# Last attention: heads divided in the step of their value products, links of routing and norms spread between long operations

## The edit

- DVE divides the heads of duo s-3 at the end of step s instead of at the start of step s+1, and reads the logits and ranks there.
- The links of choosing, norms, placing and of the norms for the attention itself become four generators; one link of each is issued between long operations, and six rounds more at the end of an odd step or of one that begins a part of the norm coming back. `BACK_LINKS` begins part 5 in step 4 instead of 5, and the links of a part run on into the next step.
- A quad's norm has 15 parts instead of 16 (the square of the difference and its factor are one operation).
- PE ranks quad g in step 2g + 10 after the logits, instead of at the end of step 2g + 9.
- POOL adds rows that came back after it has made `based` and issued the next four gathers (in step 4 before, as it was); sends begin in step 11 instead of 10.

```diff
@@ -2085,7 +2085,7 @@
 BACK_BY_POOL = 6
 BACK_PARTS = [range(0, 1), range(1, 2), range(2, 3), range(3, 4), range(4, 6), range(6, 8), range(8, 12), range(12, 16)]
 BACK_AT = {2: [3], 3: [4, 5], 4: [6, 7], 5: [8], 6: [9, 10], 7: [11], 8: [12], 9: [13], 10: [14], 11: [15]}
-BACK_LINKS = {2: 3, 3: 4, 5: 5, 7: 6, 11: 7}
+BACK_LINKS = {2: 3, 3: 4, 4: 5, 7: 6, 11: 7}
 
 
 def attention_into_experts(core, d, out):
@@ -2261,13 +2261,17 @@
 
                 pool.wait_ge(core.cleared, 2 * CLEARS * DMA_INC)
                 pool.wait_ge(const_ready, 1)
-                for s in range(STEPS_ALL):
-                    c = s - 3
+                def add_backs(s):
                     duos = [duo for duo in BACK_AT.get(s, []) if duo >= BACK_BY_POOL]
                     if duos:
                         pool.wait_ge(back_both, BACK_BY_POOL)
                     for duo in duos:
                         add_back(duo)
+
+                for s in range(STEPS_ALL):
+                    c = s - 3
+                    if s == 4:
+                        add_backs(s)
                     if inside(c):
                         if c >= 2:
                             pool.wait_ge(added, c - 1)
@@ -2276,9 +2280,12 @@
                                                 ALU.add).then_inc(based_ready, 1)
                         if BACK_AHEAD + c < DUOS:
                             bring_back(BACK_AHEAD + c)
-                    if s >= 10:
-                        g, k = (s - 10) // 2, s % 2
+                    if s != 4:
+                        add_backs(s)
+                    if s >= 11:
+                        g, k = (s - 11) // 2, (s - 11) % 2
                         d.send(core, pool, g, k, 2 * g + 1)
+                d.send(core, pool, 4, 1, 9)
                 d.send(core, pool, 5, 0, None)
                 d.send(core, pool, 5, 1, 11)
                 d.send(core, pool, 6, 0, None)
...
+                    for part in range(CHOOSE_PARTS):
+                        choose_part(g, part)
+                        yield
+                    tally_first(g)
+                    yield
+                    tally_second(g)
+                    yield
 
                 def take_logits(n, tiles, at, bank):
                     dve.wait_ge(logits_made, n + 1)
+                    ins.then_inc(slot_link, 1)
+
                 def take_ranks(g, late):
                     dve.wait_ge(ranked, g + 1)
-                    settled()
+                    dve.wait_ge(slot_link, slottings[0])
                     nc.vector.tensor_tensor(d.ranks[:], rank_of(late), w["route_region"][:].unsqueeze(1).to_broadcast([P, QUAD, EXPERTS]),
                                             ALU.add).then_inc(rank_taken, 1)
 
-                def place(g):
+                PLACE_PARTS = 3
+
+                def places_of(g):
                     one_hot = d.one_hot[g % 2]
                     dve.wait_ge(rank_taken, g + 1)
-                    mark(nc.vector.tensor_tensor(d.placed[:], one_hot[:], d.ranks[:].unsqueeze(1).to_broadcast([P, 2, QUAD, EXPERTS]),
-                                                 ALU.mult))
-                    settled()
-                    mark(nc.vector.tensor_reduce(d.pos[:].rearrange("p k t -> p (k t)"), d.placed[:].rearrange("p k t e -> p (k t) e"),
-                                                 AX, ALU.add))
-                    settled()
+                    slotting(nc.vector.tensor_tensor(d.placed[:], one_hot[:], d.ranks[:].unsqueeze(1).to_broadcast([P, 2, QUAD, EXPERTS]),
+                                                     ALU.mult))
+                    yield
+                    dve.wait_ge(slot_link, slottings[0])
+                    slotting(nc.vector.tensor_reduce(d.pos[:].rearrange("p k t -> p (k t)"), d.placed[:].rearrange("p k t e -> p (k t) e"),
+                                                     AX, ALU.add))
+                    yield
+                    dve.wait_ge(slot_link, slottings[0])
                     nc.vector.tensor_copy(d.slot[:, :, QUAD * g:QUAD * g + QUAD], d.pos[:]).then_inc(d.slotted, 1)
+                    yield
+
+                def place(g):
+                    some_links(places_of(g), PLACE_PARTS)
 
                 def shifts(tiles):
                     nc.vector.scalar_tensor_tensor(shift[:, tiles], core.mean[:, tiles], -1.0, core.rstd[:, tiles],
@@ -2452,6 +2483,11 @@
                     some_links(links_back(n), NORM_LINKS)
                     shifts(tiles_back(n))
 
+                def scale_back(n):
+                    yield from links_back(n)
+                    shifts(tiles_back(n))
+                    yield
+
                 arrived(core, dve, "const", name, "moe3", "route", "dispatch")
                 dve.wait_ge(const_made, 1)
                 nc.vector.tensor_tensor(constant[:], y_of(0), w["attn3_bo"][:], ALU.add).then_inc(const_ready, 1)
...
@@ -2501,39 +2536,26 @@
                     ins.then_inc(route, 1)
                     dve.wait_ge(route, links[0])
 
+                choosing, norming, placing, to_back = (iter(()) for _ in range(4))
+                LAST_LINKS = 6
+
                 for s in range(STEPS_ALL):
-                    f, b = s - 4, s - 2
+                    f, c, b = s - 4, s - 3, s - 2
                     duos = BACK_AT.get(s, [])
                     own = [duo for duo in duos if duo < BACK_BY_POOL]
-                    to_back = links_back(BACK_LINKS[s]) if s in BACK_LINKS and not duos else iter(())
+
+                    def one_of_each():
+                        some_links(placing, 1)
+                        some_links(choosing, 1)
+                        some_links(norming, 1)
+                        some_links(to_back, 1)
+
                     if s < 2:
                         whole_part(s + 1)
-                    norming = (s - 5) // 2 if s % 2 == 1 else None
-                    spilled = (s - 6) // 2 if s % 2 == 0 else None
-                    choosing = (s - 9) // 2 if s % 2 == 1 else None
-                    if inside(f):
-                        pv = h_bank[:, 0:2 * HEADS * (hd + 1)].rearrange("p (n d) -> p n d", d=hd + 1)
-                        dve.wait_ge(headed, 2 * f + 2)
-                        if s >= 8:
-                            dve.wait_ge(logits_made, s - 7)
-                            if s >= 10:
-                                dve.wait_ge(ranked, (s - 8) // 2)
-                            take_logits(s - 8, 2, 2 * (s - 8), h_bank)
-                            if s >= 10 and s % 2 == 0:
-                                take_ranks((s - 10) // 2, False)
-                        nc.vector.reciprocal(inverse[:], pv[:, :, hd]).then_inc(inverted, 1)
-                        dve.wait_ge(inverted, f + 1)
-                        nc.vector.tensor_tensor(
-                            heads[:].rearrange("p t (h d) -> p (t h) d", d=hd), pv[:, :, 0:hd],
-                            inverse[:].unsqueeze(2).to_broadcast([P, 2 * HEADS, hd]), ALU.mult).then_inc(normed, 1)
-                    if s >= 10 and s % 2 == 0:
-                        place((s - 10) // 2)
-                    for n in range(5):
-                        choose_parts(choosing, n, n + 1)
-                        norm_parts(spilled, 7 + n, 8 + n)
-                        some_links(to_back, 1)
+                    one_of_each()
                     if inside(b):
                         tops(b)
+                    one_of_each()
                     if s == STEPS_ALL - 1:
                         multiply(0)
                         multiply(1)
@@ -2542,38 +2564,56 @@
                         dve.wait_ge(based_ready, f + 1)
                         nc.vector.tensor_tensor(pair(core.x, f).rearrange(flat), h_bank[:, 256:512], based[f % 2][:].rearrange(flat),
                                                 ALU.add).then_inc(added, 1)
+                    one_of_each()
                     if inside(b):
-                        shift_down(b)
+                        shift_down(b, 0)
+                        one_of_each()
+                        shift_down(b, 1)
+                    one_of_each()
                     if inside(f):
                         dve.wait_ge(added, f + 1)
                         nc.vector.bn_stats(core.stats[:, 2 * f], core.x[:, 2 * f])
+                        one_of_each()
                         nc.vector.bn_stats(core.stats[:, 2 * f + 1], core.x[:, 2 * f + 1]).then_inc(duo_stats_made, 1)
-                    for duo in own:
-                        add_back(duo, 0)
-                    choose_parts(choosing, 5, 6)
-                    norm_parts(spilled, 12, 13)
-                    for duo in own:
-                        add_back(duo, 1)
-                    choose_parts(choosing, 6, 7)
-                    norm_parts(spilled, 13, 14)
+                    for k in range(2):
+                        for duo in own:
+                            add_back(duo, k)
                     for duo in duos:
```

(93 more changed lines are left out.)

6 lines of the change are left out of this document (5 added, 1 removed).

## What the kernel has to compute

```python
qh = (q @ q_w.T + q_b).reshape(b, nq, h, c).transpose(0, 2, 1, 3)
kh = (kv @ k_w.T + k_b).reshape(b, nkv, h, c).transpose(0, 2, 1, 3)
vh = (kv @ v_w.T + v_b).reshape(b, nkv, h, c).transpose(0, 2, 1, 3)
attn = jax.nn.softmax(jnp.einsum('bhqc,bhkc->bhqk', qh, kh) * SCALE, axis=-1)
out = jnp.einsum('bhqk,bhkc->bhqc', attn, vh)
out = out.transpose(0, 2, 1, 3).reshape(b, nq, h * c) @ o_w.T + o_b
...
x = x + out
logits = layernorm(x) @ router_w.T + experts_bias
rw, sel = jax.lax.top_k(logits, 2)
```

## The kernel as it stood

| | before |
|---|---|
| median of 3 runs | 1481.79 us (1479.78 to 1483.79) |
| the profiled execution | 1482.97 us, span 1481.2 us |
| DVE / PE busy, whole span | 1004.9 us (68%) / 1279.2 us (86%) |
| POOL / ACT busy, whole span | 592.9 us (40%) / 889.2 us (60%) |
| 1149 to 1180 us: DVE / PE / POOL busy of 31.0 | 28.31 / 24.69 / 25.22 us |
| 1240 to 1260 us: DVE / PE / POOL busy of 20.0 | 18.69 / 18.50 / 9.39 us |
| 1292 to 1330 us: DVE / PE / POOL busy of 38.0 | 25.69 / 31.95 / 20.61 us |

### Its profile

The page is one execution under the profiler, slowest core; times in us unless marked ns, Lnnn a source line. Parts: engine busy times, 40 slices in busy tenths (PEclk is TensorE's granted clock), DMA queues, the critical chain, the costliest instruction groups (busy, mean ns, idle before and its releaser), DMA issues. The chain is left out here.

```text
span 1481.2 us, 43563 instructions
## 1 busy us (share of the span) xinstructions
PE 1279.2 (86%) x17135; PEld 1095.4 (74%) x17143; DVE 1004.9 (68%) x2579; ACT 889.2 (60%) x2064; POOL 592.9 (40%) x583
## 2 busy tenths in 40 slices
PE   7999999989999997999258996699966788888994
PEld 5898999976788896788125653499954677788994
DVE  7788898764543422999777786755548989763445
ACT  4666666643444453999736652566635677626884
POOL 2443333330000001343246661376537775453662
PEclk8999999999999999999679997899987999999997
DMA  6511110019997000331000001022211111112335
GB/s 193 198 37 32 37 27 3 3 30 166 169 162 77 1 1 15 101 112 63 1 15 20 20 10 59 19 81 70 69 56 51 45 45 44 33 37 72 94 87 188
DMA packets 148825, 94.13 MB, mean 64 GB/s; under 512 B 56240, under 2 KB 136624, under 8 KB 148112
## 3 DMA queue, kind: packets, MB, share of 16 engines
q1 hardware_dynamic: 139984, 73.51, 22.9%
q0 software_dynamic: 8640, 17.84, 4.0%
HBM read 51.32 MB, written 39.99 MB: 62 GB/s over the span
## 5 line engine op out<-in xcount | busy, mean ns | idle before, releaser
L1756 POOL DMA_INDIRECT moe_x_rows<-moe_rows,moe_source x71 | 85.5, 1205 | 84.7 <-DVE moe_source L1848 50.0
L439 POOL TENSOR_TENSOR wide_probs<-wide_probs,wide_key_mask 128x512 f32<-128x512 f32 x44 | 63.9, 1471 | 120.5 <-ACT wide_probs L623 120.5
L919 POOL TENSOR_TENSOR attn_col_bd<-attn_col_t,group_mask_sb 128x1024 f32<-128x1024 f32 x32 | 60.6, 1894 | 106.6 <-ACT attn_row_t L1150 106.6
L889 POOL MEMSET attn_v_bd<- 128x576 f32 x2 | 1.2, 614 | 250.9 <-POOLq L168 250.9
L2482 DVE TENSOR_TENSOR moe_hidden<-banks,moe_gate 128x256 f32<-128x256 f32 x103 | 43.1, 424 | 80.2 <-ACT moe_gate L2680 75.8
L2291 POOL DMA_INDIRECT moe_results<-moe_y_rows,moe_until_blocks x71 | 68.7, 968 | 49.8 <-issue 29.7
L2076 POOL DMA_INDIRECT moe_rows<-moe_xhat,moe_slot x64 | 62.2, 972 | 45.2 <-DVE moe_slot L2419 26.0
L3300 ACT ACTIVATE moe_router<-banks,moe_rb_sb 128x512 f32<-128x512 f32 x64 | 41.4, 689 | 63.1 <-PE banks L3433 45.4
L2227 POOL DMA_INDIRECT moe_until_blocks<-moe_results,moe_slot x64 | 60.9, 951 | 43.5 <-POOLq L168 25.4
L2905 PE MATMUL banks<-moe_xb_t,moe_until_blocks 128*128 128x128 f32 x568 | 75.0, 275 | 0.0
L2905 PEld LDWEIGHTS banks<-moe_xb_t,moe_until_blocks 128*128 128x128 f32 x568 | 69.0, 192 | 0.0
(11 more groups left out here) (467 smaller groups left out, 4319.3 us busy)
## 6 DMA issues: line engine op xcount, KB each, us to landing
moe_rows<-route_empty_sb SPq DMA_DIRECT2D x8, 2624.0 KB, 23.2
attn_ctx<-in_ctx_t SPq DMA_DIRECT2D x48, 128.0 KB, 2.1
moe_until_blocks<-moe_rows SPq DMA_DIRECT2D x71, 66.0 KB, 1.9
moe_pack_sb<-in_moe_pack SPq DMA_DIRECT2D x8, 578.0 KB, 3.9
moe_results<-moe_y_rows SPq DMA_DIRECT2D x71, 64.0 KB, 1.5
moe_w_sb<-in_moe_w SPq DMA_DIRECT2D x2, 2048.0 KB, 7.2
moe_until_back<-moe_results SPq DMA_DIRECT2D x16, 256.0 KB, 5.9
moe_pack_sb<-in_moe_pack SPq DMA_DIRECT2D x9, 384.0 KB, 4.5
```

The source lines that it names most:

```text
L439: nc.gpsimd.tensor_tensor(some, some, keys, ALU.mult).then_inc(masked, 1)
L919: nc.gpsimd.tensor_tensor(col_bd[:], col_t[u.parity][:].unsqueeze(1).to_broadcast(shape), w["group_mask"][:].unsqueeze(2).to_broadcast(sha ...
L1756: nc.gpsimd.indirect_dma_start(x_rows[b % GATHERS][:], None, rows, bass.IndirectOffsetOnAxis(ap=source[:, b:b + 1], axis=0)).then_inc(gath ...
```

## Expected

In the last attention GpSimd's list was taken to set the first half's step, with VectorE busy 18.7 of 20 us in the second. Gains of 7, 4 and 4 us, 15 us reaching the end, gave 1467 us, range 1456 to 1478.

## Measured

Faster: a run takes 0.61% less time than it did.

The changed kernel takes 1473.59 us, median of 8 runs (1470.23 to 1477.16), against 1481.51 us, median of 8 runs (1479.61 to 1487.51): a ratio of 0.9939, 95% interval 0.9924 to 0.9954, or 7.9 us less. The prediction was 1467 us with a range of 1456 to 1478.

The account below looks back on a forecast made before the run.

Parts of the forecast that it names:

- GpSimd's waits, 7 us: First half of the last attention: covering four GpSimd waits of 1.7 to 2.1 us for just-issued gathers gains about 7 us.
- Sends behind the last addition, 4 us: Last attention, first half: sends following the last addition remove VectorE's 3.41 us idling; 4 us with slower TensorE work behind.
- Spread links, 4 us: Second half of last attention: spreading covers links' waits, rank product leaves odd step's tail; 0.6 us a step, seven times.
- The tail keeps its length: Behind the last division: GpSimd's chain of waiting for slots until 1303.54, then sending, stays as long; 15 us reach the end.
- The way to the slower side: Last attention: later additions delay VectorE's statistics, late norm links hold ScalarE's rows; 1.5 us in eight steps, 1487 us; slower 0.06.

## Afterwards

### Why the prediction's number held and its reasons did not

The main cause of the measured gain (1481.5 to 1473.6 us) is the spreading of VectorE's links between long operations. With the same links run together at the end of each step and everything else as changed, the kernel took 1491.2 us; with GpSimd's additions also put back in front of the gathers, 1482.8 us, where spread links gave 1467.7 us. Against one bundle a step, spread links are worth 15 to 18 us; against the groups of the kernel before, which part of the gain is theirs and which the earlier division's and the later rank product's wasn't measured. GpSimd's new order, which was to bring most of the gain, brought none by itself. That the time fell inside the range all the same is luck in part: a gain larger than its term stood in for one that did not come.

- **GpSimd's waits, 7 us: this step failed.** The waits of 1.7 to 2.1 us for the gather just issued did vanish, and GpSimd's last addition ended 8 us earlier. But GpSimd's new order alone made the kernel slower, 1489.1 us. Covering the waits was taken as a gain because GpSimd's list seemed to set the step; where its tensor operations would land in VectorE's step was not asked. They landed on VectorE's links: small operations that take 0.16 us stood still until GpSimd's operation ended, 9.8 us in all against 2.4 us before. With gathers of about the same time in place of the additions, none stood still and the kernel took 1481.8 us. The trace of the changed kernel shows 9.4 us of the same, but so does that of the changed kernel with the additions put back in front (9.8 us), which was the fastest (1467.7 us): with spread links the standing still comes with either order.
- **Sends behind the last addition, 4 us: it came in its own step and was lost in front of it.** The 3.41 us of waiting in the step of the first sends went: that step took 16.1 us before, 12.7 us with GpSimd's order alone and 8.8 us in the changed kernel. But 4.69 us of waiting came in step 5, where the addition now stands behind four gathers, and the division in front of that step came 3.1 us later, counted from GpSimd's first gather (115.4 and 118.5 us). Counted so, the ninth division came 4.2 us earlier (131.5 and 127.3 us), where the prediction had taken 11 us off for this term and the one above.
- **Spread links, 4 us: the mechanism was right, the size about half of what the stretch gained.** The last seven steps went from 65.9 to 57.6 us. Of these 8.3 us, links took 4.0 us less (21.5 to 17.5, although there were 160 in place of 139 in the stretch) and VectorE idled 3.8 us less. The links' own time was thus sized well; what the term left out is TensorE, which had stood behind the links: with the links in one bundle it waited 18.5 us ahead of the value products, spread 5.6 us. TensorE's granted clock was 1.00 instead of 0.91 in this stretch and its busy time 54.9 instead of 59.4 us; how much of the gain is the clock's isn't separated.
- **The tail keeps its length: right, for another reason.** From the last division to the last send it took 45.6 us before and 46.5 us after. GpSimd's wait of 8.17 us for slots, which was to stay, is gone, and sends that start a step later in its list stand in its place.
- **The way to the slower side was real in part.** It named later additions that make VectorE's statistics wait, and 1487 us. GpSimd's order alone came to 1489.1 us. VectorE's waits for additions are there (8.1 us in four in the changed kernel), but with the same late place and no tensor operations on GpSimd the loss was gone, so most of that loss was the standing still.

One term was not in the sum at all: the division of heads now stands ahead of the norm links that it stood behind, and the first division came 4.7 us earlier counted from GpSimd's first gather (45.3 and 40.6 us), with spread links and with one bundle (40.9 us) alike. What that alone is worth wasn't measured.

Thus 14.8 us were forecast and 7.9 us came, from a different sum: what spread links, the earlier division, the later rank product and the later sends bring together, 13.7 us as the changed kernel with the additions put back in front shows (1481.45 to 1467.71 us), less what GpSimd's new place for the additions costs. That cost is 5.9 us by the medians with spread links (1467.7 and 1473.6 us; ratios 0.9907, 0.9887 to 0.9927, and 0.9939, 0.9924 to 0.9954), but the stage itself was 184.5 and 184.9 us long in the two traces, so what makes it up stays open. With VectorE's old order, GpSimd's whole new order (later additions and later sends) costs 7.7 us.

### What to carry to other kernels

Small dependent operations on an engine that sets the step were cheapest here a few at a time behind long operations: there one started 0.07 us after its neighbour instead of 0.20 us (over seven steps 0.11 us each on average instead of 0.15), and no bundle of them stood ahead of what another engine waits for. Before moving elementwise work of GpSimd to cover a wait, look at what VectorE does at that moment: here small operations on SBUF stood still until GpSimd's operation ended, up to 1.7 us in place of 0.16. A wait that vanishes from one engine's list is worth something only if the step of the engine behind it gets shorter.

### What the runs showed of the hardware

A VectorE operation on 4 elements a partition, with both inputs in SBUF, took 1.67 us instead of 0.16 us when GpSimd multiplied 512 elements a partition, and ended within 0.03 us of it (it began 0.58 us before GpSimd's operation, for a reason that no run shows). Maxima that read PSUM kept their time in the same step (2.28 us), and the issue of GpSimd's gathers alone delayed none of these links (0.15 to 0.16 us each in the run without additions). The Trainium skill, "SBUF — State Buffer", section "Who interferes with whom" ("A DVE instruction with two SBUF inputs contends with a GpSimd instruction that reads SBUF"), says the same. The trace agrees with these numbers, and adds that an operation with the same tensor as both inputs stands still too: the square of `rstd`, 0.58 us instead of 0.16 with GpSimd's order alone. An operation with a single SBUF input did as well: with the links in one bundle behind the division, a `TENSOR_SCALAR` of 4 elements that took 0.16 us elsewhere took 1.70 us and ended within 0.04 us of GpSimd's product.

TensorE's granted clock fell to 0.50 behind waits of 4.53 and 2.46 us in the kernel before, and was 1.00 over the seven steps in which the changed kernel let it wait no more than 1.0 us at a time.
